# Loading x at once, warming TensorE, spreading the scores later and moving a bias, in a two-layer graph attention kernel

## The chip, the cores and the metric

The kernel runs on one NeuronCore of a Trainium2 chip. The metric is the device time of one execution in microseconds; lower is better. Changes of less than about 0.2% (3 us) can't be told from none here.

## The reference

Two graph attention layers over 8192 nodes with 128 features, each followed by a residual and a layer norm. The adjacency is a dense 8192 x 8192 int32 array of which about 0.4% is set.

```python
h = node_features @ W.T + b_W
a1, a2 = (a_vec[:D_OUT], a_vec[D_OUT:])
e = (h @ a1)[:, None] + (h @ a2)[None, :] + b_a[0]
e = jnp.where(e > 0, e, 0.2 * e)
scores = jnp.where(adjacency_matrix > 0, e, jnp.float32(NEG_INF))
attention = jax.nn.softmax(scores, axis=1)
h_prime = attention @ h
...
x = _layernorm(x + _L0_gnn_ref(...), axis=-1)
x = _layernorm(x + _L1_gnn_ref(...), axis=-1)
```

The second layer has no slope: its scores are `s_src[:, None] + s_dst[None, :] + b_att`, with the same mask and softmax.

## The kernel before, in words

The 8192 rows are 64 tiles of 128. Since the score is a sum of a row part and a column part, and the slope only asks for its sign, the softmax is a product of two 0/1 masks (edge with a positive sum, edge with a negative sum) with two weighted copies of h, `wts_pos` and `wts_neg` (each tile has a high and a low half in fp16, and a denominator column). TensorE multiplies masks by weights, 128 matmuls a tile (64 node tiles, two kinds; line 1156, and line 1209 for tiles 0 and 1). Every engine runs a program of its own that is written out by hand; semaphores order them.

**Features.** x is read in 16 chunks of 512 nodes. SP loads a chunk into one of four slots (lines 294 to 306; from the fifth on it waits until a slot's transposes are done), with the four quarters of adjacency tile 0 between them. On TensorE, `transpose_x` (line 1112) turns a chunk with four transposes, ACT copies it out (`copy_xT`, line 461), `make_h` (line 1124) multiplies it by W and the two score vectors, and `spread_s2` (line 1135) spreads the column scores over all partitions, one chunk behind; ACT copies those into `s2_row` (line 465). The score vectors come from two small products (lines 1102 and 1103) that wait for three constants on ACT's queue. DVE (`take_h`) copies the scores (line 657), adds the bias b0 to h (line 660), and takes the largest value of the chunk (line 710); at chunks 10 and 12 it also compares half of tile 0's row with its threshold (line 721).

**Weights.** POOL reduces the maxima over partitions (line 1069), DVE forms scales, and then eight groups of eight node tiles are weighted, from the last group to the first. DVE makes the products for `wts_pos` and for three of eight groups of `wts_neg` (line 264); ACT makes the other five (`y_neg`, line 524). ACT then makes the high halves (line 274), DVE the low halves (line 280). TensorE sums h over the nodes first (line 1198), since `wts_neg` lies over h; each high half of `wts_neg` waits for its part of that. Beside this run the masks of the first tiles: ACT makes edge flags from the int32 adjacency (`make_present`, line 475) and the signs of half the row (`make_signs`, line 483); DVE compares the other half (`make_branch`, line 673), joins (`make_edges_low` line 682, `make_edges_high` line 690) and packs them (`make_codes`, lines 699 and 704). SP transposes the packed words by DMA (line 328) and DVE unpacks two masks from them (`make_masks`, line 789). As soon as groups are ready, TensorE multiplies shares (16 matmuls, one group) of tile 0, and between the last ones those of tile 1:

```python
beside = {5: (0, 1, 2), 6: (3, 4, 5), 7: (6, 7)}
...
    pe.wait_ge(lo_pos, n + 1)
    pe.wait_ge(lo_neg, n + 1)
    share(0, n).then_inc(shares_done, 1)
```

The masks of tile 2 are made one quarter after the other as the shares of tile 0 end.

**The loop over tiles.** For tile t, TensorE multiplies; between its matmuls it turns the finished first-layer row of tile t-2 and makes the second layer's features of it (lines 1165 and 1171), for which ACT copies the turned row (line 514). DVE makes the masks of tile t+1, packs t+2, folds tile t-1 (`fold_tile`, line 831 on: adds the residual `x_res` and takes statistics), compares t+3, and normalises (line 851) once POOL has the inverse deviation (`inverse_std`, lines 1072 and 1074). POOL also sums the second layer's features (`add_h`, line 1078). SP loads the residual of tile n (line 319) behind the store of tile n+1's words. ACT makes flags and signs of tile t+3. The second layer follows with the same adjacency words, and no int32 loads.

## Time and profile before

| | us |
|---|---|
| median of 3 runs | 1489.86 (1488.16 to 1489.89) |
| the profiled execution's own time | 1489.88 |
| span in its profile, first to last instruction | 1488.1 |
| TensorE busy (matmuls) | 1442.9 (97% of the span) |
| DVE busy | 1222.7 (82%) |
| ACT busy | 923.5 (62%) |
| POOL busy | 257.3 (17%) |

The span is the profiled execution from its first to its last instruction; its time is 1.8 us longer. Busy time is that of an engine's instructions; matmuls overlap one another, so a busy TensorE isn't one at its peak. PEclk is the clock that TensorE was granted, as a part of the full one. The chain of waits is the chain of work that ended last, followed back from the end of the stretch: at each step to what released it. "Idle before" is an engine's idle time ahead of a group of instructions, with what ended it.

### The profile page before, as it was taken

How to read it: one execution, taken by the hardware profiler on the slowest of the kernel's cores; microseconds unless marked ns; L12 is line 12 of the kernel's file. 1: busy time of each engine (PE TensorE's matmuls, PEld its weight loads, DVE VectorE, ACT ScalarE, POOL GpSimd, SP SyncE). 2: the span in 40 equal slices, each digit the busy share in tenths (PEclk: the TensorE clock that was granted, in tenths of full speed). 3: DMA queues.
4: the chain of work that ended last, by engine and by line, in shares of the span. 5: the costliest groups of instructions: out<-in, count | busy, mean ns of one | idle time of the engine just before them, and what ended most of it. 6: DMA issues, size and time to landing. Idle time of an engine off the chain costs nothing.

```text
span 1488.1 us, 36363 instructions
## 1 busy us (share of the span) xinstructions
PE 1442.9 (97%) x12874; PEld 1269.7 (85%) x12874; DVE 1222.7 (82%) x2796; ACT 923.5 (62%) x853; POOL 257.3 (17%) x327
## 2 busy tenths in 40 slices
PE   8669999999999999999999999999999999999998
PEld 7557888888888888888888888888788888888886
DVE  5989898888888889888888888877777777777775
ACT  6999888888888888888888888863001000010000
POOL 0002121212212122121222212121110001000010
PEclk9889999999999999999999999999999999999999
DMA  8579999999999999999999999951211111111110
GB/s 274 176 244 351 338 353 345 330 353 339 337 346 314 360 329 362 340 324 357 339 345 327 352 332 350 318 152 51 64 55 56 59 53 55 55 54 58 53 55 23
DMA packets 173626, 348.85 MB, mean 234 GB/s; under 512 B 78752, under 2 KB 124448, under 8 KB 140832
## 3 DMA queue, kind: packets, MB, share of 16 engines
q1 hardware_dynamic: 172592, 348.24, 71.8%
q10 hardware_dynamic: 1008, 0.26, 0.1%
q8 instruction: 16, 0.26, 0.1%
q14 instruction: 10, 0.08, 0.0%
HBM read 302.32 MB, written 29.36 MB: 223 GB/s over the span
## 4 chain that ended last, share of the span: by engine, by line
PE 90%; DVE 5%; ACT 2%; DMA 1%; issue 1%; POOL 1%; ACTq 0%; DVEq 0%; POOLq 0%
PE psum L1156 57%; PE psum L1246 30%; PE psum L1171 1%; ACT present L475 1%; PE psum L1124 1%; PE psum L1209 1%; DMA adj_in<-in_adj 1%; DVE masks L789 0%; PE psum L1165 0%; DMA b_sb<-in_b_col 0%; ACT edges L483 0%; PE psum L1112 0%; DVE edges L699 0%; DVE scratch L264 0%; DVE edges L690 0%
## 5 line engine op out<-in xcount | busy, mean ns | idle before, releaser
L1156 PE MATMUL psum<-wts_neg,masks 128*128 128x258 f16 x3968 | 883.3, 274 | 0.0
L1156 PE MATMUL psum<-wts_pos,masks 128*128 128x258 f16 x3968 | 883.2, 273 | 0.0
L475 ACT ACTIVATE present<-adj_in,sig_bias 128x2048 fp8e3<-128x2048 int32 x256 | 503.9, 1991 | 3.2 <-issue 1.9
L1156 PEld LDWEIGHTS psum<-wts_pos,masks 128*128 128x128 fp8e4 x3968 | 387.4, 98 | 50.2
L1156 PEld LDWEIGHTS psum<-wts_neg,masks 128*128 128x128 fp8e4 x3968 | 386.2, 97 | 51.2
L1246 PE MATMUL psum<-s_row,masks 128*128 128x258 f16 x3584 | 412.5, 273 | 2.9 <-DVE masks L789 2.9
L1246 PEld LDWEIGHTS psum<-s_row,masks 128*128 128x128 fp8e4 x3584 | 349.7, 98 | 55.5 <-issue 3.4
L1072 POOL TENSOR_TENSOR veps<-mv,eps 128x1 f32<-128x1 f32 x128 | 152.1, 1189 | 1145.9 <-DVE mv L845 1145.9
L789 DVE TENSOR_SCALAR masks<-words 128x1024 uint16<-128x1024 uint16 x768 | 269.1, 419 | 76.0 <-DMA words<-codes 37.7
L483 ACT ACTIVATE edges<-s_row,neg_thr 128x2048 int8<-128x2048 f32 x128 | 255.1, 1994 | 54.7 <-DVE codes L704 54.7
L632 ACT ACTIVATE acc<-psum,scale_first 128x258 f32<-128x258 f32 x64 | 30.5, 477 | 402.9 <-PE psum L1246 396.4
L673 DVE TENSOR_SCALAR edges<-s_row,thr 128x4096 uint8<-128x4096 f32 x63 | 148.1, 2351 | 0.1
L851 DVE TENSOR_SCALAR scratch<-scratch,mv,rstd 128x128 f32<-128x128 f32 x128 | 53.2, 416 | 75.7 <-POOL rstd L1074 70.1
L699 DVE SCALAR_TENSOR_TENSOR edges<-edges 128x1024 uint32<-128x1024 uint32 x64 | 78.5, 1226 | 6.6
L962 DVE SCALAR_TENSOR_TENSOR words<-present 128x1024 uint16<-128x1024 uint16 x64 | 78.1, 1220 | 1.2
L690 DVE SCALAR_TENSOR_TENSOR edges<-edges,present 128x1024 uint32<-128x1024 uint32 x64 | 77.8, 1216 | 0.6 <-ACT present L475 0.6
L682 DVE TENSOR_TENSOR edges<-present,edges 128x1024 uint32<-128x1024 uint32 x64 | 77.6, 1213 | 0.0
L1074 POOL TENSOR_TENSOR rstd<-veps,minus_half 128x1 f32<-128x1 f32 x128 | 72.0, 562 | 10.0
L1246 PE MATMUL psum<-wts_neg,masks 128*128 128x258 f16 x512 | 67.3, 273 | 0.0
L831 DVE TENSOR_TENSOR scratch<-acc 128x258 f32<-128x258 f32 x128 | 53.8, 420 | 10.5 <-ACT acc L633 8.0
L1209 PE MATMUL psum<-wts_neg,masks 128*128 128x258 f16 x128 | 35.0, 311 | 23.1 <-DVE wts_neg L280 11.5
L1246 PEld LDWEIGHTS psum<-wts_neg,masks 128*128 128x128 fp8e4 x512 | 49.9, 98 | 7.3
(146 smaller groups left out, 884.9 us busy)
## 6 DMA issues: line engine op xcount, KB each, us to landing
adj_in<-in_adj SPq DMA_DIRECT2D x256, 1024.0 KB, 6.8
words_dram<-words SPq DMA_DIRECT2D x64, 256.0 KB, 6.2
present<-words_dram SPq DMA_DIRECT2D x64, 256.0 KB, 2.6
xh_dram<-scratch SPq DMA_DIRECT2D x64, 128.0 KB, 6.3
masks<-in_x SPq DMA_DIRECT2D x16, 256.0 KB, 4.4
x_res<-in_x SPq DMA_DIRECT2D x64, 64.0 KB, 5.8
x_res<-xh_dram SPq DMA_DIRECT2D x64, 64.0 KB, 1.8
out<-scratch SPq DMA_DIRECT2D x64, 64.0 KB, 1.6
```

The lines of the kernel that those rows point to most:

```text
L475: nc.scalar.activation(present[:, q, :].bitcast(FLAG), adj_in[:, q, :], ACT.Sigmoid, bias=sig_bias[:, 0:1], scale=64.0, saturate=False).th ...
L483: nc.scalar.activation(edges[:, q, :].bitcast(I8), s2_row[:, q * CH:(q + 1) * CH], ACT.Sign, bias=neg_thr[:, ds(t, 1)]).then_inc(signs_mad ...
L673: nc.vector.tensor_scalar(edges[:, 0:2, :].rearrange("p q c -> p (q c)"), s2_row[:, 0:2 * CH], thr[:, ds(t, 1)], NEG_BYTE, ALU.is_gt, ALU. ...
L682: nc.vector.tensor_tensor(to, present[:, 0:2, :].rearrange("p q c -> p (q c)").bitcast(U32), to, ALU.bitwise_and).then_inc(edges_low, 1)
L690: nc.vector.scalar_tensor_tensor(to, to, POS_BITS, present[:, 2:4, :].rearrange("p q c -> p (q c)").bitcast(U32), ALU.bitwise_xor, ALU.bit ...
L699: nc.vector.scalar_tensor_tensor(of[:, 0], of[:, 1], 2, of[:, 0], ALU.logical_shift_left, ALU.bitwise_or).then_inc(pairs_made, 1)
L789: return nc.vector.tensor_scalar(dst[:, QK * q:QK * (q + 1)].rearrange("p k i -> p (k i)").bitcast(U16), src.rearrange("p k i -> p (k i)") ...
L962: nc.vector.scalar_tensor_tensor(flat, words_in[:, b, :], 1, words_in[:, b, :], ALU.logical_shift_right, ALU.bitwise_or).then_inc(any_made, 1)
L1072: nc.gpsimd.tensor_tensor(veps[:, :], mv[:, b, 1:2], eps[:, :], ALU.add).then_inc(veps_s, 1)
L1074: nc.gpsimd.tensor_tensor(rstd[:, b:b + 1], veps[:, :], minus_half[:, :], ALU.pow).then_inc(done, 1)
L1156: last = nc.tensor.matmul(acc_ps[b][kind][:, 0:COLS], stationary(masks[:, b, kind], j), wts[:, j, :], start=(n == 0), stop=(n == TILES - 1))
L1246: done = nc.tensor.matmul(to[:, 0:COLS], stationary(mask, j), wts[:, j, :], start=(j == GJ * first), stop=(j == GJ * last + GJ - 1))
```

## The change

All 16 chunks of x have a place of their own, in the memory of `wts_pos`, and SP loads them without waits, six ahead of the adjacency's first quarter and four after each of the first two; w0 and the score vectors are loaded by SP ahead of x. TensorE first does nine products of a zeroed tile. The product with b0 and the score constant are made later (TensorE at chunk 9, DVE at chunk 10) and no longer lie ahead of the features. h is stored without its bias; DVE copies nine chunks of it and ACT seven, and POOL adds b0 to the residual instead (`add_bias`). All score spreading follows the last feature product; ACT copies three chunks of it before the exponentials and thirteen after them. Tile 0's comparison, signs, last flags and edges move into the weights' part, and the order there shifts by one step; DVE makes five groups of negative products and ACT three. The mean over nodes no longer waits for the second layer's constants.

```diff
-        x_in = masks[:, 1]...[:, 0:XSLOTS * XT * D].rearrange("p (b k d) -> p b k d", b=XSLOTS, k=XT)
+        x_in = wts_pos[:, :, :]...[:, 0:TILES * D].rearrange("p (b k d) -> p b k d", b=CHUNKS, k=XT)
...
-        neg_on_dve = (0, 3, 6)
+        neg_on_dve = (0, 1, 3, 4, 6)
+        h_on_dve = (1, 3, 4, 5, 8, 9, 12, 13, 14)
+        squares = scratch[:, 1, 6 * D:7 * D]
...
-        xT_ps, s2_ps, small_ps, mean_ps = bank[0:2], bank[6:8], bank[7], bank[5]
+        xT_ps, s2_ps, small_ps, mean_ps = (bank[0], bank[1], bank[6]), bank[6:8], bank[7], bank[5]
...
 SP
-            load_x(0)
-            load_x(1)
-            for c in range(2, CHUNKS):
-                load_x(c)
-                if c % 3 == 2 and c // 3 < QUARTERS:
-                    q = c // 3
-                    sp.dma_start(adj_in[:, q, :], adj_v[0, 0, :, q, :]).then_inc(adj_landed[q], 16)
+            for dst, src in ((w0_sb[:, :], w0), (a12_sb[:, :], a12)):
+                sp.dma_start(dst, src).then_inc(const_in, 16)
+            load_x(0, 6)
+            for q in range(QUARTERS):
+                sp.dma_start(adj_in[:, q, :], adj_v[0, 0, :, q, :]).then_inc(adj_landed[q], 16)
+                load_x(6 + 4 * q, min(10 + 4 * q, CHUNKS))
...
 ACT
-            for c in range(CHUNKS):
-                copy_xT(c)
-                if c >= 4:
-                    copy_s2(c - 4)
-                if c % 3 == 0 and c >= 6:
-                    make_present(c // 3 - 2, 0)
+            for c in range(CHUNKS + 3):
+                if c < CHUNKS:
+                    copy_xT(c)
+                if c >= 3 and c - 3 not in h_on_dve:
+                    copy_h(c - 3)
+                if c in (6, 10, 14):
+                    make_present(c // 4 - 1, 0)
             nc.scalar.activation(veps[:, :], sig_bias[:, 0:1], ACT.Exp)
-            for c in range(CHUNKS - 4, CHUNKS):
+            for c in range(3):
                 copy_s2(c)
             act.wait_ge(bias_ready, 1)
...
-            act.wait_ge(s2_copied, CHUNKS)
-            make_signs(2, 0)
-            make_signs(3, 0)
+            for c in range(3, CHUNKS):
+                copy_s2(c)
...
             flags_beside = (
+                ((S_, 2, 0), (S_, 3, 0), (P_, 3, 0)),
                 ((P_, 0, 1), (P_, 1, 1)), ((S_, 2, 1), (P_, 2, 1)), ((S_, 3, 1), (P_, 3, 1)),
                 ((P_, 0, 2), (P_, 1, 2)), ((S_, 2, 2), (P_, 2, 2)), ((S_, 3, 2), (P_, 3, 2)),
-                ((P_, 0, 3), (P_, 1, 3)), ((S_, 2, 3), (P_, 2, 3)))
+                ((P_, 0, 3), (P_, 1, 3)))
...
 DVE
+            nc.vector.memset(rep[:, :], 0.0).then_inc(dve_const, 1)
...
-                nc.vector.tensor_tensor(
-                    h_all[:, c * XT:(c + 1) * XT, :].rearrange("p (n k) d -> p n k d", n=2), h_ps(c % 2)[:, :, :, 0:D],
-                    b0_row[:, :].unsqueeze(1).unsqueeze(1).to_broadcast([P, 2, 2, D]), ALU.add).then_inc(h_out, 1)
+                if c in h_on_dve:
+                    nc.vector.tensor_copy(h_all[:, c * XT:(c + 1) * XT, :].rearrange("p (n k) d -> p n k d", n=2),
+                                          h_ps(c % 2)[:, :, :, 0:D]).then_inc(h_out_dve, 1)
...
             for c in range(CHUNKS):
                 take_h(c)
...
-                if c in (10, 12):
-                    dve.wait_ge(h_added, 1)
-                    dve.wait_ge(s2_copied, CHUNKS // 2)
-                    half = c // 2 - 5
-                    nc.vector.tensor_scalar(edges[:, half, :], s2_row[:, half * CH:(half + 1) * CH], thr[:, 0:1],
-                                            NEG_BYTE, ALU.is_gt, ALU.add).then_inc((branch_half, branch_made)[half], 1)
+                if c >= 1:
+                    largest_h(c - 1)
+                if c == 10:
+                    score_constant()
+            largest_h(CHUNKS - 1)
...
-            make_edges_low(0)
+            dve.wait_ge(h_rhs_ready, 4)
+            thresholds(0, TILES)
...
             row_exponents()
+            dve.wait_ge(h_added, 1)
+            dve.wait_ge(s2_copied, CHUNKS // 2)
+            make_branch(0)
             for n in range(NG):
...
-                if n == 0:
-                    make_edges_high(0)
-                    make_codes(0)
-                if n == 2:
+                if n in (0, 2, 5):
+                    make_edges_low((0, 2, 5).index(n))
+                if n == 3:
                     make_masks(0)
-                if n in (1, 3, 6):
-                    if n > 1:
-                        make_edges_high(n // 3)
-                        make_codes(n // 3)
-                    make_branch(1 + n // 3)
-                if n in (2, 4, 7):
-                    make_edges_low((2, 4, 7).index(n) + 1)
-                if n == 5:
+                if n in (1, 4, 7):
+                    make_edges_high(n // 3)
+                    make_codes(n // 3)
+                    make_branch(n // 3 + 1)
+                if n == 6:
                     dve.wait_ge(lo_neg, early)
                     make_masks(1)
...
+            make_edges_low(3)
             dve.wait_ge(later_in, 16 * LATER)
-            nc.vector.tensor_tensor(b0_row[:, :], w1_sb[:, :], w1_sb[:, :], ALU.mult).then_inc(squared, 1)
+            dve.wait_ge(lo_pos, NG)
+            nc.vector.tensor_tensor(squares, w1_sb[:, :], w1_sb[:, :], ALU.mult).then_inc(squared, 1)
...
-                fold_tile(fold, t - 1, 1 - n % 2, cst[:, 5:6], acc_copied, x_res_landed[(n - 1) % 2],
-                          16 * (u + (n - 1) // 2 + 1), stats_made)
+                fold_tile(fold, t - 1, 1 - n % 2, cst[:, 5:6], acc_copied, x_biased, t, stats_made)
...
 POOL
+            def add_bias(n, u=0):
+                b = n % 2
+                pool.wait_ge(x_res_landed[b], 16 * (u + n // 2 + 1))
+                nc.gpsimd.tensor_tensor(x_res[:, b, :], x_res[:, b, :], b0_row[:, :], ALU.add).then_inc(x_biased, 1)
...
                     t = 2 * u + k + 1
+                    add_bias(k + 2, u)
                     inverse_std(t, 1 - k, stats_made, veps_made, rstd_made)
                     add_h(t - 1, k)
...
 TensorE
+            pe.wait_ge(dve_const, 1)
+            for _ in range(WARM):
+                nc.tensor.matmul(warm_ps[:, 0:P], rep[:, :], rep[:, :], start=True, stop=True)
+            score_weights()
             pe.wait_ge(eye_in, 16)
-            for c in range(CHUNKS + 3):
+            for c in range(CHUNKS + 2):
                 if c < CHUNKS:
                     transpose_x(c)
-                if c == 1:
-                    small_products()
-                if 2 <= c < CHUNKS + 2:
+                if c >= 2:
                     make_h(c - 2)
-                if c >= 3:
-                    spread_s2(c - 3)
+                if c == 9:
+                    score_biases()
+            for c in range(CHUNKS):
+                spread_s2(c)
...
-            pe.wait_ge(later_in, 16 * LATER)
-            pe.wait_ge(h_out, CHUNKS)
+            for c in (CHUNKS - 2, CHUNKS - 1):
+                wait_h(pe, c)
```

`WARM` is 9 and `CONSTS` is 2. On ACT's queue the identity is followed by W transposed, the column of b0, the score's constant and the row of b0.

## Rows read from the trace of the kernel before

**Rows 1.** Busy time of each engine in three stretches, granted clock, DMA share.

```profile
core 0: us, PE busy (x) PEld busy (x) DVE busy (x) ACT busy (x) POOL busy (x), PEclk, DMA share, GB/s
...
142.40:146.10 3.70, 0.30 (x4) 0.02 (x2) 3.42 (x10) 2.65 (x4) 0.00 (x0) 0.90 1.09 441
146.10:152.20 6.10, 6.10 (x28) 4.42 (x29) 2.98 (x6) 6.10 (x5) 3.18 (x3) 0.50 1.12 309
152.20:980.00 827.80, 827.80 (x7519) 733.48 (x7518) 725.52 (x1497) 719.24 (x516) 187.12 (x171) 1.00 1.02 336
```

**Rows 2.** Chain of waits, 0 to 52 us: start us, us, what.

```profile
2.16 6.68 DMA b_sb<-in_b_col
...
10.85 1.82 PE psum L1124 x8
...
21.24 0.44 PE psum L1112 x4
21.67 0.90 PE psum L1124 x8
...
34.20 0.61 DVE wts_neg L660
...
34.83 0.69 DVE chunk_max L710
...
36.83 1.28 DVE edges L721
...
42.19 0.21 DVE cst L735
...
45.28 1.23 DVE scratch L264
...
50.19 1.22 DVE scratch L264
```

**Rows 3.** Chain of waits, 100 to 150 us.

```profile
102.58 8.98 PE psum L1209 x80
...
145.79 0.25 ACT rep L514
```

**Rows 4.** Busy time in two stretches; DMA share and GB/s are the last columns.

```profile
18.00:22.00 4.00, 4.00 (x39) 4.00 (x38) 3.33 (x8) 3.16 (x5) 0.00 (x0) 1.00 1.03 396
...
10.00:30.00 20.00, 20.00 (x157) 19.88 (x157) 13.94 (x35) 13.14 (x20) 0.00 (x0) 1.00 0.88 307
```

**Rows 5.** Groups of ACT, 44 to 112 us: xcount | busy us, mean ns | idle before.

```profile
L475 ACT ACTIVATE present<-adj_in,sig_bias 128x2048 fp8e3<-128x2048 int32 x12 | 23.6, 1988 | 0.0
...
L274 ACT ACTIVATE wts_pos<-scratch 128x1024 f16<-128x1024 f32 x8 | 8.4, 1052 | 0.4 <-DVE wts_neg L280 0.3
...
L475 ACT ACT_TABLE_LOAD x1 | 1.3, 1283 | 0.0
```

**Rows 6.** Instructions of ACT in order of time, 39 to 42 us: start us, us.

```profile
40.27 1.11 ACT L465 COPY s_row<-psum 128x512 f32<-128x512 f32 x2
```

**Rows 7.** Groups of DVE, 45.28 to 102.42 us.

```profile
L264 DVE TENSOR_TENSOR scratch<-wts_neg,vK 128x1024 f32<-128x1024 f32 x8 | 9.7, 1217 | 0.0
L280 DVE SCALAR_TENSOR_TENSOR wts_pos<-wts_pos,scratch 128x1024 f16<-128x1024 f16 x7 | 8.5, 1220 | 0.0
L673 DVE TENSOR_SCALAR edges<-s_row,thr 128x4096 uint8<-128x4096 f32 x3 | 7.1, 2350 | 0.1
...
L690 DVE SCALAR_TENSOR_TENSOR edges<-edges,present 128x1024 uint32<-128x1024 uint32 x3 | 3.7, 1220 | 0.6 <-ACT present L475 0.6
...
L704 DVE SCALAR_TENSOR_TENSOR codes<-edges 128x512 uint32<-128x512 uint32 x3 | 2.1, 692 | 0.1
```

**Rows 8.** POOL and SP in order of time, 168 to 182 us, and the residual's loads, 170 to 980 us.

```profile
170.96 0.36 SPq L319 DMA_DIRECT2D x_res<-in_x  x1
...
176.25 2.28 POOL L1072 TENSOR_TENSOR veps<-mv,eps 128x1 f32<-128x1 f32 x1 [10.02 <-DVE mv L845]
...
179.20 0.46 POOL L1078 TENSOR_TENSOR h_rhs<-h_rhs,scratch 128x128 f32<-128x128 f32 x1
...
DMA to landing us min/median/max: 2.2/5.8/8.6
```

More of the change, by code:

```diff
@@ L282, in low_half, with wait_h @@
                 slot.rearrange("p (j d) -> p j d", d=D), ALU.mult, ALU.add)
+        def wait_h(engine, c):
+            if c in h_on_dve:
+                engine.wait_ge(h_out_dve, h_on_dve.index(c) + 1)
+            else:
+                engine.wait_ge(h_out_act, c + 1 - sum(d < c for d in h_on_dve))
         def stationary(mask, j):
@@ L293, in _, with load_x @@
         def _(sp):
[L294 to L306 removed]
+            def load_x(first, last):
+                for c in range(first, last):
+                    sp.dma_start(x_in[:, c].rearrange("p (k e) d -> p k (e d)", e=2), x_chunks[c]).then_inc(
+                        x_in_landed[c], 16)
+            for dst, src in ((w0_sb[:, :], w0), (a12_sb[:, :], a12)):
[4 more added lines that the diff above has]
+                load_x(6 + 4 * q, min(10 + 4 * q, CHUNKS))
             for dst, src in ((w1_sb[:, :], w1), (b1_row[:, :], b1.to_broadcast([P, D])),
@@ L1078, in add_h @@
                 nc.gpsimd.tensor_tensor(hsum[:, :], hsum[:, :], xh[:, b, D:2 * D], ALU.add).then_inc(hsum_added, 1)
+            def add_bias(n, u=0):
+                b = n % 2
+                pool.wait_ge(x_res_landed[b], 16 * (u + n // 2 + 1))
+                nc.gpsimd.tensor_tensor(x_res[:, b, :], x_res[:, b, :], b0_row[:, :], ALU.add).then_inc(x_biased, 1)
+            pool.wait_ge(bias_in, 16 * BIASES)
+            for t in range(2):
+                add_bias(t)
             pool.wait_ge(hsum_done, 1)
@@ L1098, in _, with score_weights, score_biases @@
         def _(pe):
-            def small_products():
+            def score_weights():
                 pe.wait_ge(const_in, 16 * CONSTS)
-                nc.tensor.matmul(small_ps[:, 0:2], w0_sb[:, :], a12_sb[:, :], start=True, stop=True)
+                nc.tensor.matmul(small_ps[:, 0:2], w0_sb[:, :], a12_sb[:, :], start=True, stop=True).then_inc(
+                    small_done, 1)
+            def score_biases():
+                pe.wait_ge(bias_in, 16 * BIASES)
+                pe.wait_ge(h_rhs_ready, 1)
                 nc.tensor.matmul(small_ps[:, 2:4], b0_sb[:, 0:1].to_broadcast([P, P]), a12_sb[:, :], start=True,
@@ L1227, in _ @@
             pe.wait_ge(squared, 1)
-            nc.tensor.matmul(square_ps[:, 0:D], ones[:, :], b0_row[:, :], start=True, stop=True).then_inc(squares_summed, 1)
+            nc.tensor.matmul(square_ps[:, 0:D], ones[:, :], squares, start=True, stop=True).then_inc(squares_summed, 1)
             for t in range(2, 5):
```

82 lines of the change are left out of this document (42 added, 40 removed).

## Prediction

> **What bounds the kernel now.** I read the stages first (busy time by window), then the chain of waits through the opening, then the groups of DVE and ACT inside it. From 152 us to 980 us TensorE is busy in all of 827.8 us at the full clock, while DVE has about 1.7 us idle for each of the 58.7 tiles in it (7519 matmuls, 128 a tile) [rows 1]. So the middle is bound by TensorE, and an edit before it is worth what it moves the moment from which TensorE runs without a pause. That moment comes late, and there is one more pause behind it: 3.4 us idle at 142.4 us, then 6.1 us at the granted clock 0.50, the lower level, which at half speed loses another 3.0 us [rows 1].
>
> Ahead of it the features set the pace. The first feature matmul starts at 10.85 us because the products with the attention vectors wait for b0's column, the fourth of ACT's small loads, 6.68 us under way; four of them then take 1.82 us, against 0.90 us once the clock is up [rows 2]. A chunk costs TensorE 0.44 (transposes of x) + 0.90 + 0.44 (spreading the scores, a like row) = 1.78 us. From about 31 us it is DVE that is late: 0.61 us to add the bias, 0.69 us for the maximum, and two halves of tile 0's threshold comparison at 1.28 us put in between. The last maximum ends at 42.19 us and the first weight product starts at 45.28 us, 3.1 us of serial constants later; the third product starts at 50.19 us, so denominators and row exponents take some 2.5 us beside two products [rows 2]. I call that start T0. From T0 DVE is the busy engine up to 102.4 us, when the seventh group of weights is ready; TensorE begins its last unbroken run at 102.58 us: five shares (a share is 16 matmuls, an eighth of a tile) in 8.98 us, so 1.80 us a share. Seven shares are left, so tile 2 starts at about 102.6 + 12.6 = 115.2 us [rows 3], which is T0 + 69.9.
>
> **The features' part.** Removed: the wait for b0's column, the spreading (16 x 0.44 us) and the bias add; DVE keeps nine of the sixteen copies of h, ACT takes seven. On DVE a chunk is 1.4 us where it copies and about 0.8 us where it doesn't, 1.1 on average, so TensorE with 0.90 + 0.44 = 1.34 us is the bound.
> Start: nine warming matmuls at the cold 0.46 us end near 5.2 us; the score product takes 0.6. On SP's queue the two constants now go ahead of x, which costs x two issue slots of about 0.5 us, so x can be turned from about 5.8 us. Three cold groups of transposes (0.88 each) put the first feature matmul at 8.6 us; at the worst it stays at 10.85.
> Run: 16 x 0.90 + 13 x 0.44 + 0.4 for the cold rest = 20.5, end 29.1 us.
> DMA: ahead of the end of the last chunk lie 7.3 MB (4.2 of x, 3.1 of the adjacency). Where DMA had a backlog it moved 396 GB/s, and 307 GB/s over 10 to 30 us, where SP waited for slots [rows 4]. From about 5 us that gives 23.5 or 28.9 us; it is wanted at 25.6. So the cost is between nothing and 3.3 us. I take 0.6, near the first row, since SP no longer waits. End 29.7.
> Tail: score copy 0.1, ACT's copy of h 0.6, maximum 0.7: 31.1 us, and 3.1 of constants: 34.2. Beside it ACT loads its table (1.28 us [rows 5]), copies three score chunks (two in 1.11 us [rows 6]; 0.53 apiece, taken here and below) and makes the exponentials: 34.5. **T0 moves from 45.3 to 34.5, -10.8 us.**
>
> **What is given back in the weights' part.** From T0 DVE took 57.1 us to the seventh group [rows 2, 3]. In the new order the point from which TensorE never waits again is not that group but the masks of tile 1, made one step later (step 6) and before that step's low halves. To there, by the groups of DVE [rows 7]: 57.1; plus two more products for the negative weights 2.4; plus edges of tile 0, which lay under POOL's reduction, 1.2 (an operation of the size of the edges in the rows); less one set of edges and codes, 1.22 twice and 0.69 = 3.1 (three sets before, two now); less the last pair of low halves, 2.4 and 0.3 for their columns; the comparison of tile 0 replaces that of tile 3 (2.35 each). That is 54.9.
> New waits: 13 score copies of 0.53 = 6.9 us now sit on ACT ahead of the first high halves, and behind those the signs and flags of tile 0. ACT's 6.9 + 2.0 (two high halves) + 0.3 + 1.3 (table) + 5.8 (two signs, one flag) = 16.3 [rows 5], from 0.65 before T0: 15.6. DVE comes for them after five products, the 2.5, the comparison, one set of edges and a pair of low halves: 14.8 by the means, 14.0 when the overlap of neighbours (0.08) is taken off. It waits 1.6, where it waited 0.6 for a flag before: 55.9. So TensorE runs from 34.5 + 55.9 = 90.4 us, with ten shares left (three, four and three): 18.0 us, 108.4 us. It pauses some 4 us shortly before; behind the pause at 142 us the granted clock was 0.50 for 6.1 us [rows 1]. I count 1.4 us of such a stretch behind 90.4: 0.7 more. **Tile 2 starts at 109.1 in place of 115.2: -6.1.** The last low halves come in time: 2.7 + 3.1 + 2.35 + 2.7 behind the masks, T0 + 66.8, and TensorE wants them after seven shares, T0 + 68.5.
>
> **The pause at 142 us.** It ends with ACT's copy of the first layer's turned row at 145.79 us [rows 3], which stands behind signs that wait for DVE's codes. DVE is tied to TensorE by the last share of tile 0, so the pause moves with it. ACT stands a little worse: it has 6.9 us of copies more and only two groups of scalings less. With what POOL's add may cost there I count 0.8 us more idle, between none and 2. **Sum -10.8 + 4.7 + 0.8 = -5.3.**
>
> **The steady loop.** POOL now adds b0 to the residual, 0.46 us by its like add, 64 times [rows 8]. The add for tile t+1 stands ahead of tile t's inverse deviation, so DVE's normalisation waits behind a load as well. The load goes out at 170.96 and takes 5.8 us by the median: 176.8, against 176.25, when POOL gets the statistics. It already stays 2.28 us on its first instruction there. So a delay of 0.5 to 1 us, inside DVE's 1.7 us idle: nothing. Other edits (squares in the scratch, small loads moved, TensorE no longer waiting for the later constants before the mean) are off the path: nothing.
>
> The profiled execution took 1489.88 us, the median is 1489.86; 1489.9 - 5.3 = **1484.6 us**. A measurement can tell about 0.2%, 3.0 us.
>
> **Rivals.**
> A. *Features slower than forecast.* DMA gives 307 GB/s, or the warming leaves the clock at the lower level, and two chunks run at half speed as the first did before: +2.7 us either way (the late x is partly absorbed). For it: the small loads of the first 10 us; against: 396 GB/s under backlog. 1487.3 us.
> B. *The clock falls while scores are spread alone.* Before, transposes for the scores lay between matmuls; now 16 groups come in a row, some 8 us. At the lower level a group takes 0.88 us, above ACT's 0.53, so 13 take 4.5 us longer, and DVE's wait of 1.6 grows by that: 1489.1 us. The trace shows no such stretch; up to 42 us transposes and matmuls ran mixed, at 0.44 and 0.90.
> The Trainium skill's "TensorE: Matmul & The Clock Gate" (Part 4, PE-mode transpose) says that transposes don't count as activity for the clock the way matmuls do; by it B is what happens, and the sum would be 1489.1 against 1484.6.
> C. *The gain is used up* by the pause at 142 us and by the later tiles' loads: TensorE starts sooner but waits on DMA, at a share of 1.02 in the middle [rows 1]. Against it: there it kept TensorE busy throughout. 1489.9.
> D. *The pause dissolves*, as DVE and ACT stand better: 3.4 + 3.0 more, 1478 us. Little speaks for it.
> E. *Slower: POOL's add stops the loop.* It decides from a delay of 1.7 us a tile at DVE's normalisation; each further 0.1 costs 58.7 x 0.1 = 5.9 us. The longest landing is 8.6 us [rows 8], 2.8 above the median; if that became usual and the delay were 1.9, 1484.6 + 11.8 = 1496 us. For it: landing and statistics nearly coincide. Against: only some tiles, and later masks are made a tile ahead.
>
> **How the numbers follow.** Forecast 0.60, its own range 1482 to 1487; A 0.14, B 0.09, C 0.05, D 0.06, E 0.06. Faster by over 0.2% (below 1486.9): forecast, D, and a third to a half of A: 0.72. Within: the rest of A, B and C: 0.22. Slower: 0.06. The range 1480.0 to 1489.2 leaves out E, most of D and C, and single cases at the ends.
>
> **What would show it.** Right: first weight product near 34.5 us, no spreading before the last feature matmul, DVE waiting about 1.6 us for tile 0's flags, TensorE unbroken from about 90 us, the pause again with some 4 us of idle, ending near 140.5. Wrong: a T0 above 37, score transposes at 0.88 us a group, masks of tile 1 past 92 us, or more than 1.7 us a tile of DVE waiting for POOL.

## The result, and the profile after

The change makes the kernel slower: **1494.09 us** median (1491.83 to 1496.66, nine runs) against 1489.86 (nine runs beside them), ratio **1.0035 [1.0025, 1.0044]**, about 4 to 5 us. The forecast was 1484.6 us, range 1480.0 to 1489.2. The profiled execution took 1494.82 us with a span of 1493.0; before they were 1489.88 and 1488.1.

| moment, us | before | forecast | after |
|---|---|---|---|
| first feature matmul | 10.85 | 8.6 | 11.16 |
| last maximum ends | 42.2 | 31.1 | 35.6 |
| first weight product (T0) | 45.28 | 34.5 | 39.4 |
| DVE's wait for tile 0's flags | 0.6 | 1.6 | 4.9 |
| masks of tile 1 | 90.1 | 90.4 | 98.7 |
| ACT's copy that ends the pause | 145.79 | near 140.5 | 149.73 |
| time of the run | 1489.9 | 1484.6 | 1494.8 |

The opening is 5.9 us shorter up to T0, not 10.8, and what follows T0 gives back 9.8 us up to the end of the pause, not 5.5. Here is the chain of waits of the changed kernel from 0 to 125 us (start us, us, what), the answer to [rows 2, 3]:

```profile
2.64 7.36 DMA wts_pos<-in_x
...
11.16 1.73 PE psum L1150 x8
12.89 0.85 PE psum L1138 x4
13.75 1.19 PE psum L1150 x8
...
21.76 0.44 PE psum L1138 x4
22.20 0.89 PE psum L1150 x8
...
29.19 1.07 PE psum L1150 x8
...
30.45 0.60 DVE wts_neg L672
...
34.34 0.58 ACT wts_neg L474
34.94 1.28 ACT L507
...
42.27 0.64 PE psum L1161 x4
42.93 0.63 ACT s_row L479
43.56 0.14 issue
...
56.11 2.01 ACT present L489
...
58.22 1.24 DVE edges L715
...
98.75 16.33 PE psum L1240 x128
```

Four things are to be read in it. The chain starts with a load of x (its third chunk), 7.36 us under way; TensorE waits for it and then runs the first groups slowly (four matmuls in 1.73 us, 0.89 later on). With the matmuls of chunk 12, which end at 30.26 us, the chain leaves TensorE: DVE copies chunks 12, 13 and 14 one after the other and has no pause up to the last maximum. Behind the features the scores show a pattern of 0.64 + 0.63 + 0.14: transposes into a bank, ACT's copy out of it, and the hand-over, one after the other. And the flags of tile 0 (present L489) end a wait of DVE. DVE's waits between 30 and 62 us, changed kernel (line waited for: us in total, times, longest):

```profile
DVE edges L715 <- ACT present L489: 4.9, 1, 4.9
DVE vK L777 <- ACT v L512: 1.6, 1, 1.6
```

The start of the features, the spreading of the scores and the stretches that answer to [rows 1] (changed kernel, busy time by window, columns as in [rows 1]):

```profile
4.00:6.00 2.00, 0.96 (x9) 0.91 (x9) 0.16 (x1) 0.65 (x2) 0.00 (x0) 1.00 0.60 139
8.35:14.19 5.84, 5.26 (x23) 4.86 (x24) 0.17 (x1) 1.58 (x3) 0.00 (x0) 0.50 0.98 347
...
38.49:41.48 2.99, 2.99 (x13) 2.26 (x14) 2.52 (x4) 2.09 (x5) 0.00 (x0) 0.50 0.01 5
41.48:47.78 6.30, 5.50 (x38) 3.87 (x39) 6.06 (x15) 5.48 (x9) 0.00 (x0) 0.99 0.01 3
98.75:103.00 4.25, 4.25 (x20) 2.99 (x21) 4.14 (x6) 2.50 (x5) 0.00 (x0) 0.50 0.74 276
...
145.93:150.03 4.10, 0.28 (x4) 0.01 (x1) 3.82 (x10) 2.53 (x4) 0.01 (x1) 1.00 1.00 406
...
160.00:980.00 820.00, 819.34 (x7437) 725.38 (x7436) 720.81 (x1483) 714.85 (x514) 208.87 (x228) 1.00 1.02 337
```

The middle is still TensorE's: 819.34 of 820 us busy. So most of the loss is made ahead of it: of the 4.9 us between the two spans, 3.9 lie ahead of the copy that ends the pause. The pause is there again (4.10 us), and it ends as before with ACT's copy of the turned row, behind signs that waited for DVE's codes (ACT in order of time, changed kernel: start us, us):

```profile
147.82 2.00 ACT L497 ACTIVATE edges<-s_row,neg_thr 128x2048 int8<-128x2048 f32 x1 [1.57 <-DVE codes L729]
149.73 0.24 ACT L527 COPY rep<-psum 128x128 f32<-128x128 f32 x1
```

### The profile page after: what moved, and what is told of

It is laid out like the page before. It is cut to its first block, busy times and chain, and to the rows that moved or that the text cites. A ratio compares the mean times of both kernels' runs of the same rounds, so it can differ in the third digit from the quotient of the medians.

```text
span 1493.0 us, 36478 instructions
## 1 busy us (share of the span) xinstructions
PE 1448.2 (97%) x12892; PEld 1271.6 (85%) x12892; DVE 1223.3 (82%) x2789; ACT 922.1 (62%) x844; POOL 282.0 (19%) x391
## 4 chain that ended last, share of the span: by engine, by line
PE 83%; DVE 8%; issue 3%; DMA 3%; ACT 2%; POOL 1%; SPq 0%; DVEq 0%; ACTq 0%; POOLq 0%
PE psum L1187 49%; PE psum L1277 30%; DVE masks L804 2%; DMA words<-codes 1%; PE psum L1240 1%; PE psum L1150 1%; PE psum L1202 1%; DVE edges L724 1%; POOL veps L1086 1%; DVE edges L715 1%; DMA wts_pos<-in_x 0%; DMA adj_in<-xh_dram 0%; PE psum L1138 0%; PE psum L1161 0%; PE psum L1196 0%
## 5 line engine op out<-in xcount | busy, mean ns | idle before, releaser
L1187 PE MATMUL psum<-wts_neg,masks 128*128 128x258 f16 x3968 | 882.3, 273 | 0.0
L489 ACT ACTIVATE present<-adj_in,sig_bias 128x2048 fp8e3<-128x2048 int32 x256 | 504.1, 1992 | 2.9 <-DMA adj_in<-in_adj 1.6
L1086 POOL TENSOR_TENSOR veps<-mv,eps 128x1 f32<-128x1 f32 x128 | 137.5, 1074 | 523.6 <-DVE mv L860 523.4
L1097 POOL TENSOR_TENSOR x_res<-x_res,b_row 128x128 f32<-128x128 f32 x64 | 42.1, 659 | 622.2 <-DMA x_res<-in_x 622.2
L1277 PE MATMUL psum<-wts_neg,masks 128*128 128x258 f16 x512 | 67.3, 273 | 0.0
```

What stands on the lines that cost most here:

```text
L489: nc.scalar.activation(present[:, q, :].bitcast(FLAG), adj_in[:, q, :], ACT.Sigmoid, bias=sig_bias[:, 0:1], scale=64.0, saturate=False).th ...
L1086: nc.gpsimd.tensor_tensor(veps[:, :], mv[:, b, 1:2], eps[:, :], ALU.add).then_inc(veps_s, 1)
L1187: last = nc.tensor.matmul(acc_ps[b][kind][:, 0:COLS], stationary(masks[:, b, kind], j), wts[:, j, :], start=(n == 0), stop=(n == TILES - 1))
L1277: done = nc.tensor.matmul(to[:, 0:COLS], stationary(mask, j), wts[:, j, :], start=(j == GJ * first), stop=(j == GJ * last + GJ - 1))
```

## The experiments

All are edits of the changed kernel. A ratio is to the kernel before, run beside them on the same chip; the changed kernel's own is 1.0035.

**The small loads.** The loads of b0's column, ba and b0's row (L462) leave ACT's queue at the start:

```
-  (b0_sb, b0_col, bias_in), (ba_sb, ba, bias_in), (b0_row, b0, bias_in)   # ACT, first thing
+  if c == 3: load_biases()                                               # ACT, behind copy_xT(3)
```

> The three small loads of b0 and ba leave ACT's queue at the start and are issued by ACT after the fourth copy of a transposed chunk (L465). Theory (their many small packets share the DMA engines with x from 3 to 8 us and so delay the first chunks): x's chunks 0 to 2 land by about 4.5, 5.4 and 6.3 us instead of 5.74, 8.3 and 10.0, TensorE keeps its high clock from the warming products on, the first feature matmul comes at 7 to 8 us instead of 11.16, the first weight product at 36 to 37 us instead of 39.38, and the kernel takes 2 to 3.5 us less than the changed kernel. Rival 1 (x itself is as slow, whatever stands beside it): landings and time within 0.5 us of the changed kernel's. Rival 2 (the chain of the features is bound by DVE and ACT behind the first chunks): the first feature matmul comes 3 us earlier, but the last maximum and the first weight product move by less than 1 us.

Measured: 1490.14 us, ratio 1.0010 [1.0000, 1.0020], some 3.7 us less than the changed kernel. The loads between 3 and 8 us, changed kernel (packets and rate; then by queue: packets, MB, share of the 16 DMA engines; q1 is SP's queue, q10 ACT's):

```profile
DMA packets 1207, 0.85 MB, mean 170 GB/s; under 512 B 339, under 2 KB 1207, under 8 KB 1207
...
q1 hardware_dynamic: 828, 0.80, 59.5%
q10 hardware_dynamic: 379, 0.04, 5.7%
```

and in this run:

```profile
DMA packets 1575, 1.58 MB, mean 316 GB/s; under 512 B 90, under 2 KB 1567, under 8 KB 1567
...
q1 hardware_dynamic: 1572, 1.58, 105.7%
```

379 packets with 0.04 MB on ACT's queue halve what SP's queue moves. Without them chunks 0 to 2 land at 4.65, 5.35 and 6.66 us (5.74, 8.3 and 10.0 with them), and the first feature matmul starts at 7.19 us, at the full clock (1.06 us for four in the list of instructions, where the changed kernel took 1.94). Rival 1 falls. But the last maximum came only 1.0 us and T0 0.8 us earlier, T0 at 38.55 instead of 36 to 37. That is about what rival 2 said, though its reason is the smaller part: the small packets now meet chunks 5 to 9, each adjacency quarter stands ahead of the chunks issued behind it, and TensorE waits for x up to 22.0 us (five waits, 2.7 us in all), and once 0.9 us for ACT's copy of h. So the mechanism held and its yield at T0 was forecast too high.

**Four banks for the scores.**

```
-  s2_ps = bank[6:8];                             spread_s2(c) waits for s2_copied >= c - 1
+  s2_ps = (bank[6], bank[7], bank[0], bank[1]);  spread_s2(c) waits for s2_copied >= c - 3
```

> The spread scores go round four PSUM banks instead of two. Theory (with two banks, transposes and copies wait for each other in turn, 0.71 us a chunk): the thirteen copies behind the exponentials come at ACT's own pace of 0.53 to 0.63 us, 6.9 to 8.2 us instead of 9.7, and DVE's wait for tile 0's last flags falls from 4.94 us to 2.5 to 3.5; tile 1's masks, and the time, come 1.5 to 2.5 us earlier. Rival (DVE's wait is replaced by another, since ACT has the same work in front of it): the copies end earlier, but tile 1's masks stay within 0.7 us of 98.70 us and the time within 0.7 us.

Measured: 1489.53 us, 1.0003 [0.9994, 1.0012], 4.8 us less than the changed kernel by the ratios, twice what was expected. Chain of waits of this run, 30 to 56 us:

```profile
38.87 5.09 ACT s_row L479 x10
```

ACT now copies without a break, 0.51 us a chunk, where the changed kernel took 1.41 for two. DVE's groups, 36 to 60 us, this run (the last column is the idle time before them):

```profile
L715 DVE SCALAR_TENSOR_TENSOR edges<-edges,present 128x1024 uint32<-128x1024 uint32 x1 | 1.2, 1225 | 1.6 <-ACT present L489 1.6
```

The wait is 1.6 us: the forecast's own number. Tile 1's masks stand at 95.3 us, 3.4 earlier at the same T0 (39.42). The rival falls. The clock, too, stayed up (this run, by window):

```profile
36.88:43.95 7.07, 6.07 (x48) 4.90 (x49) 5.51 (x22) 7.07 (x17) 0.00 (x0) 1.00 0.07 28
```

**Without the warming products** (`WARM = 9` to `WARM = 0`).

> The nine warming products are left out. Theory (the clock they raise is lost again while TensorE waits for x, 8.4 to 14.2 us): the first feature matmul comes within 0.5 us of 11.16 us, the first weight product within 0.5 us of 39.38 us, no difference in time. Rival (the warming is worth what it was meant to be): the clock rises later, the run of chunks begins slow, and the first weight product comes 1 to 2 us later.

Measured: 1493.54 us, 1.0027 [1.0016, 1.0038]. First feature matmul at 11.20 us, T0 at 39.20: as the theory said, the warming is worth nothing here, since x is not there to use it and in the changed kernel the clock is down at 0.50 from 8.35 us on (the window above). What it is worth with the small loads late, no run shows.

**Without POOL's add** (the calls of `add_bias` go, the fold waits for `x_res_landed`, and the first layer's output lacks b0).

> POOL adds no bias to the residual any more, and the fold waits for the landed residual itself, as in the kernel before (the first layer's b0 is left out of the output). Theory (POOL's add lies inside its idle time and its result is early): the steady loop keeps its pace, the time falls by less than 1 us. Rival (the add holds up the fold or the loop's other engines): the time falls by 3 us or more, and the distance between the statistics of tile 4 and tile 60 shrinks by as much.

Measured: 1493.06 us, 1.0027 [1.0017, 1.0037]. From the statistics of tile 4 to those of tile 60 it is 805.8 us here, 806.6 with the add and 806.0 in the kernel before. POOL's groups of the changed kernel, 150 to 980 us (busy us, mean ns | idle before):

```profile
L1086 POOL TENSOR_TENSOR veps<-mv,eps 128x1 f32<-128x1 f32 x58 | 119.4, 2058 | 67.6 <-DVE mv L860 67.5
L1097 POOL TENSOR_TENSOR x_res<-x_res,b_row 128x128 f32<-128x128 f32 x58 | 35.6, 614 | 543.5 <-DMA x_res<-in_x 543.5
```

Each add waits for its load, 543.5 us in all, and the deviation behind it still comes in time. Rival E of the prediction falls. What may be left to the add, 0.8 us over these 56 tiles and some 1 us of time, can't be told from none: the same distance is 805.5 to 807.8 us in the kernels that have the add.

**Both edits together** (loads behind the fourth copy, four banks).

> Both edits together: the three small loads behind the fourth copy of a transposed chunk, and four banks for the spread scores. Theory (two separate losses in one chain, T0 and DVE's wait): first weight product at 38.5 to 39 us, tile 0's last flags at 54 us, tile 1's masks at 94 to 95 us; the time is 1488 to 1489.5 us, 5 to 6 us under the changed kernel. Rival (one loss hides the other; ACT's flags of tile 3, which end the chain in the run with four banks, become the bound): within 0.7 us of the run with four banks alone, 1489.5 us.

Measured: **1486.72 us, 0.9986 [0.9976, 0.9996]**: the sign turns. That is 7.3 us less than the changed kernel by the ratios, somewhat under the 3.7 + 4.8 of the single edits; the two losses are separate ones in one chain, and the rival falls. The time is under the 1488 to 1489.5 us of the expectation. In the profiled execution x did better than expected (chunk 10 at 20.17 us, 21.98 with the loads late alone): T0 36.14, tile 1's masks 92.11. Chain of waits of this run, 60 to 150 us, and its windows:

```profile
92.16 16.18 PE psum L1246 x128
```

```profile
92.16:96.00 3.84, 3.84 (x18) 2.68 (x19) 3.73 (x6) 2.05 (x5) 0.00 (x0) 0.50 0.83 307
```

The eight shares still take 16.18 us instead of 14.4, since the first 18 matmuls run at the lower clock. The pause ends at 142.97 us.

**The small loads still later** (behind `copy_xT(12)`; `score_biases` and `score_constant` behind the last chunk; three banks, since the fourth then holds the score constants).

> The small loads leave ACT only after the thirteenth copy, when x has almost all landed; the products and sums of the score constant move behind the last chunk, and the spread scores go round three banks (6, 0 and 1). Theory (in the run with the loads behind the fourth copy, their packets held up chunks 5 to 9 instead of 0 to 2, and TensorE waited in the middle): chunks 0 to 5 land at 4.6 to 8.8 us and chunk 9 by 14.5, TensorE has no pause over 0.5 us between 8 and 26 us, the last maximum ends at 31 to 32.5 us (forecast for the changed kernel: 31.1; measured there: 35.56), the first weight product starts at 35 to 36.5 us, tile 1's masks stand at 91 to 92.5 us, and the time is 1485 to 1487.5 us. Rival (TensorE's clock or DVE's 1.33 us a chunk holds the run at its length, or ACT's flags of tile 3 take over as the bound): the last maximum comes early, but the time stays within 1 us of the run with four banks alone, 1489.5 us.

Measured: 1487.36 us, 0.9985 [0.9976, 0.9994], at the upper end of the expectation, and with the widest scatter (1483.60 to 1492.47). The profiled execution is the slowest of them and shows what held it up. Its chain of waits between 20 and 40 us:

```profile
24.34 13.38 DMA b_row<-in_b
```

The last maximum ended at 32.64 us, 0.1 past the range expected, but T0 came at 40.99, since the score constant waits for all three loads and the row took 13.38 us beside tile 1's adjacency on SP's queue. A load behind which a chain waits is no better placed late than early, if a long one runs beside it.

**Only the two loads of 4-byte packets late, the row early.**

> Only the column of b0 and the single number ba (128 packets of 4 bytes each) go behind the fourth copy; b0 as a row (128 packets of 512 bytes) stays at the start on ACT's queue. Theory (it is the count of small packets, not their bytes, that takes the DMA engines' turns): the row's 128 packets cost about as much as each of the others' 128, so chunk 2 lands between the two runs' values, at 7.5 to 9 us (6.66 without any of the three, 10.0 with all). Rival (only the packets of 4 bytes are slow): chunk 2 lands within 0.4 us of 6.66 us.

Measured: 1492.74 us, 1.0021 [1.0012, 1.0031]; chunk 2 at 8.66 us, inside the theory's range. But chunk 0 came at 7.34, later than with all three loads early (5.74), which an equal price for each packet doesn't give. By queue, 3 to 7 us, this run:

```profile
q1 hardware_dynamic: 674, 0.66, 52.4%
q10 hardware_dynamic: 144, 0.07, 20.6%
```

The row alone (packets of 512 bytes, one source read by all partitions) holds x back by 2.7 us at its first chunk (4.65 with none of the three). It is issued earlier here, too (1.67 us; 2.65 in the changed kernel), so it meets chunk 0, where it met the next ones there. So neither the count of packets nor their size explains it alone.

**Exponentials ahead of the copies.** As in the run with both edits, with one score copy ahead of the exponentials instead of three (`for c in range(3)` to `copy_s2(0)`).

> The run with the loads behind the fourth copy and four banks, and in addition the exponentials behind one score copy instead of three. Theory (DVE waits for tile 0's last flags, which ACT makes after the same sixteen copies either way): the first weight product starts about 1.0 us earlier, at 35.1 us, DVE's wait for the flags grows from 1.6 to 2.6 us, tile 1's masks stay within 0.5 us of 92.11 us and the time within 0.8 us of 1486.7 us. Rival (what the first weight product gains goes through to the end): tile 1's masks and the time come 1 us earlier.

Measured: 1487.97 us, 0.9993 [0.9984, 1.0002], no gain. From the last maximum to T0 it took 2.3 us instead of 3.3, and DVE's groups (36 to 60 us) show where that went:

```profile
L720 DVE SCALAR_TENSOR_TENSOR edges<-edges,present 128x1024 uint32<-128x1024 uint32 x1 | 1.2, 1226 | 2.6 <-ACT present L493 2.6
```

1.6 became 2.6, as expected, and from T0 to tile 1's masks it took 57.0 us instead of 56.0. (The absolute moments are later here: chunk 10 of x landed 2.3 us later than in the run with both edits.)

**Four edits at once**: the small loads on SP's queue behind x, one copy ahead of the exponentials, chunk 15 copied by DVE, and tile 0's last flags made beside the features (the score constant then comes behind the features, and the scores have three banks):

```
+  for dst, src in (b0_col, ba, b0 row): sp.dma_start(...)   # SP, behind the last chunk of x
-  for c in range(3): copy_s2(c)
+  copy_s2(0)
+  if c == 15: make_present(3, 0)                            # ACT, behind copy_xT(15)
-  h_on_dve = (1, 3, 4, 5, 8, 9, 12, 13, 14)
+  h_on_dve = (1, 3, 4, 5, 8, 9, 12, 13, 14, 15)
```

> Four edits at once, to see whether the chain up to tile 1's masks can be shortened further: the small loads go on SP's queue behind the last chunk of x, with the score constant behind the features and three banks for the scores (6, 0, 1); the exponentials stand behind one score copy instead of three; DVE takes chunk 15 out of PSUM, and ACT makes tile 0's last flags (quarter 3) in the gap behind its last copy of x. Theory (each of the waits that the run with both edits still shows, 1.3 us of TensorE for chunk 10, 1.0 us of the exponentials behind copies, 1.6 us of DVE for the last flags, is on the chain): first weight product at 34 to 35 us (36.14 there), tile 1's masks at 88.5 to 90.5 us (92.11 there), the time 1483 to 1485.5 us. Rival (from here ACT's flags of tile 3 or TensorE's shares set the end of the stretch): tile 1's masks come early, but the time stays within 0.8 us of 1486.7 us.

Measured: **1483.72 us, 0.9969 [0.9957, 0.9981]**, 5 us below the kernel before. T0 at 34.78 and tile 1's masks at 89.20 us, both as expected, as is the time. What each of the four brought, this run doesn't tell. ACT around the pause, this run:

```profile
138.20 2.00 ACT L500 ACTIVATE edges<-s_row,neg_thr 128x2048 int8<-128x2048 f32 x1 [1.11 <-DVE codes L733]
140.11 0.24 ACT L531 COPY rep<-psum 128x128 f32<-128x128 f32 x1
```

**The scores back among the features.** As with the loads behind the fourth copy, `spread_s2(c - 3)` and `copy_s2(c - 4)` in the loops over chunks again, all features copied by DVE, one bank for the scores.

> One part of the change undone: the scores are spread among the features again (the spreading of chunk c behind the features of chunk c, one bank, ACT copying the scores and DVE all features out of PSUM), with the small loads behind the fourth copy as in the run with both edits. Theory (TensorE is busy through the run of chunks, so each spreading of 0.44 us lengthens it; the price is more than the copies behind the features cost): a chunk takes 1.75 to 1.85 us instead of 1.34, the last maximum ends at 37 to 39 us (32.81 there), the first weight product starts at 40 to 42 us, tile 1's masks stand at 94 to 97.5 us, and the time is 1488.5 to 1492 us, so moving the scores back was worth 2 to 5 us once its banks were four. Rival (DVE's wait for the flags and ACT's thirteen copies cost as much as the moved work): tile 1's masks within 1 us of 92.11 us and the time within 1 us of 1486.7 us.

Measured: 1496.85 us, 1.0050 [1.0037, 1.0064]; last maximum at 45.2 us, T0 at 47.43. Slower than either side said, by the one bank, as its chain of waits shows, 10 to 45 us:

```profile
31.38 0.62 ACT s_row L483
32.01 0.14 issue
32.14 0.62 PE psum L1163 x4
32.77 0.45 PE psum L1142 x4
...
33.72 0.62 ACT s_row L483
```

A chunk takes 33.72 - 31.38 = 2.34 us, in one ring: the spreading (L1163) waits for the score copy of the chunk before, the next transposes of x (L1142) stand behind it on TensorE, and ACT copies those (the 0.5 us left out here) ahead of the next score copy. So this run doesn't tell what the part is worth. The next one does: two banks for the scores, the score constants in spare columns of bank 5 and made within chunk 9.

> The scores spread among the features again, as in the run before, but with two banks for the scores (6 and 7) in place of one, so that a spreading need not wait for the copy of the chunk before it. Theory (the 2.34 us a chunk of that run came from the one bank; TensorE's own work of 1.78 us sets the pace): last maximum at 37 to 39 us, first weight product at 40 to 42 us, tile 1's masks at 94 to 97.5 us, time 1488.5 to 1492 us. Rival (the pace comes from ACT, which copies x, scores and flags, whatever the banks): last maximum still past 42 us and the time past 1494 us.

Measured: 1486.71 us, 0.9987 [0.9977, 0.9997], **the same as the run with both edits** (0.9986). Its chain of waits, 10 to 60 us:

```profile
27.36 0.89 PE psum L1157 x8
28.25 0.44 PE psum L1166 x4
28.69 0.45 PE psum L1143 x4
...
38.99 1.22 DVE scratch L270
```

TensorE sets the pace with 1.78 us a chunk, as the theory says, and the last maximum, at 36.80 us, ends 4.0 us later than in the run with both edits. But T0 comes only 2.9 us later (38.99), with few copies left ahead of the exponentials, and tile 1's masks 1.1 us later (93.24), with no copies ahead of the flags. So the theory was right on the features and wrong on the time: moving the scores behind the features, with the copies of h that go to ACT for it, is worth nothing that these times can tell, even with four banks (in the two traces the copy that ends the pause comes 1.6 us later here, 144.53 against 142.97). As far as these runs tell, the gain over the kernel before comes from the other edits.

**TensorE kept busy ahead of tile 1's masks** (both edits, and 10, 14 and 6 products of ones in TensorE's waits).

> The run with both edits (loads behind the fourth copy, four banks), and in addition TensorE fills its waits ahead of tile 1's masks with products of ones into a bank that nobody reads: 10 ahead of the fifth share of tile 0, 14 ahead of the sixth, 6 ahead of the wait for the masks. Theory (TensorE's clock falls in these waits, and the first 18 matmuls behind the masks run at 0.50: 16.18 us for eight shares where 14.4 were forecast): the eight shares behind the masks take 14.3 to 14.7 us at the granted clock 1.00, tile 1's masks stay within 0.3 us relative to the first weight product, and the time falls by 0.5 to 1.8 us. Rival (DVE's last low halves end the shares anyway): the shares run at full clock, but the last one ends at the same distance from tile 1's masks, 16.2 us, and the time stays.

Measured: 1487.36 us, 0.9991 [0.9982, 1.0000]. The windows of the eight shares and of the pause, this run, and the copy at its end:

```profile
92.75:106.74 13.99, 13.99 (x128) 12.36 (x128) 13.78 (x22) 12.22 (x11) 0.00 (x0) 1.00 0.74 248
137.88:143.91 6.03, 0.28 (x4) 0.01 (x1) 5.62 (x14) 4.10 (x4) 1.37 (x1) 0.76 0.99 401
```

```profile
143.61 0.25 ACT L533 COPY rep<-psum 128x128 f32<-128x128 f32 x1
```

The clock half of the theory holds (13.99 us at 1.00 against 16.18, even less than expected), and the time half doesn't: the two microseconds turn up in the pause, 6.03 us against 4.1 in the run with both edits (139.20 to 143.27). It was not DVE's last low halves, as the rival had it, but the copy that ends the pause.

**One table for all of it.** ACT's copy at the end of the pause, against the span of the same execution:

| kernel | T0 | tile 1's masks | copy | span | span less copy |
|---|---|---|---|---|---|
| before | 45.28 | 90.14 | 145.79 | 1488.1 | 1342.3 |
| changed | 39.38 | 98.69 | 149.73 | 1493.0 | 1343.3 |
| small loads late | 38.55 | 97.78 | 147.91 | 1488.0 | 1340.1 |
| four banks | 39.42 | 95.32 | 145.29 | 1486.5 | 1341.2 |
| both | 36.14 | 92.11 | 142.97 | 1483.0 | 1340.0 |
| both, kept busy | 36.66 | 92.69 | 143.61 | 1485.9 | 1342.3 |
| four edits | 34.78 | 89.20 | 140.11 | 1483.6 | 1343.5 |
| two banks, among features | 38.99 | 93.24 | 144.53 | 1488.0 | 1343.5 |

The copy moves by 9.6 us between the kernels, what comes behind it by 3.5. The six kernels left out fit in: their copies lie between 145.31 and 153.76 us, their last columns between 1341.3 and 1343.3. What an edit ahead of the pause is worth is what it does to that copy. But one trace stands for each kernel here, and executions of one kernel differ by several us, so not every difference of medians shows: the small loads late took 3.7 us off the time, and 1.8 off the copy.

The last column has an order, too, and the clock gives it. At the change of layers TensorE waits 2.9 to 3.0 us for DVE's masks in all fourteen traces (the kernel before, the changed one and the twelve runs). In nine of them the granted clock falls behind that wait, in five it doesn't. The changed kernel, then the run with both edits:

```profile
1043.00:1062.00 19.00, 16.10 (x130) 13.05 (x128) 13.64 (x41) 2.95 (x8) 2.21 (x6) 0.91 0.20 56
```

```profile
1043.00:1062.00 19.00, 16.10 (x145) 13.82 (x144) 15.07 (x43) 2.22 (x6) 1.79 (x5) 1.00 0.22 64
```

A mean clock of 0.91 over 19 us costs, by this estimate, 1.7 us. With the clock at 1.00 there (small loads late, four banks, both, the row early, one bank among the features) the last column is 1340.0 to 1341.5, in the other nine 1342.3 to 1343.5. These single traces don't tell whether that goes with the kernel or with the execution.

## Why the prediction was wrong

The forecast had the copy near 140.5 us; it came at 149.73, 9.2 us later, and the time was 9.5 us above the forecast. The 9.2 split into the steps of the prediction like this:

1. **"The first feature matmul at 8.6 us": 11.16, +2.6.** The first step that failed. It counted SP's issue slots and TensorE's cold groups and left out what ACT's small loads do to x, though the kernel before shows b0's column 6.68 us under way [rows 2], and rival A had named them. With the loads late the matmul came at 7.19: the step's other terms were, if anything, too careful. At T0 that edit gave 0.8 us by itself and 3.3 with four banks (39.42 to 36.14), as x came later or sooner behind the adjacency.
2. **"Run: 20.5 us, DMA 0.6, tail": +1.9.** From the first feature matmul to the last maximum 24.4 us, forecast 22.5. A chunk at full clock cost 0.44 + 0.89, as forecast. But the clock that the warming had raised was lost while TensorE waited for x, and the first groups took 1.73 + 0.85 + 1.19 instead of 0.90 + 0.44 + 0.90, 1.5 us, of which the forecast had allowed 0.4. Another 0.8 is DVE's. The prediction took its 1.1 us a chunk "on average" and so TensorE as the bound; but three of the last four chunks are DVE's to copy, at some 1.3 us each, and from the end of chunk 12's matmuls (30.26) to the last maximum it took 5.3 us, where the forecast's terms give 4.5. It is 5.3 with the small loads late, and with both edits, too. As much as the 0.6 for DMA went into other short waits here; in the runs with the loads late TensorE lost 1.5 to 3.4 us to chunks of x behind the adjacency quarters, so it was too little there.
3. **"Tail to T0": +0.4**, since the third of the score copies ahead of the exponentials waited 0.3 us for its bank. Together +4.9: T0 at 39.4.
4. **"13 score copies of 0.53 us = 6.9 us": +3.3.** The second step that failed, and the dearer one for how easy it was to see: with two banks, transposes and copies take turns, 0.64 + 0.63 + 0.14 for every two chunks, and the clock was down for three groups behind a wait of TensorE (2.99 us from 38.49, instead of 1.9). DVE waited 4.9 us instead of 1.6, and 4.9 to 5.0 in all five traces with two banks and the scores behind the features. With four banks the same sum gives 5.09 us for ten and a wait of 1.6: the terms were right, the condition under which they hold was missing.
5. **"The pause": +1.0.** From T0 to the copy 106 us were forecast; 110.35 less the 3.3 of step 4 is 107.0. In the five traces with that wait of DVE it is 108.6 to 111.5 from T0 to the copy, so 1.0 is within their scatter.
6. **"Ten shares ... 0.7 more"** was undersized: of the last eight, 4.25 us ran at 0.50 and they took 16.33 us, 1.9 over 8 x 1.80. By the run with TensorE kept busy this cost nothing in the end, since the pause took it. The prediction carried it into its sum through the start of tile 2; the right place to sum at was the copy.

Right were the chunk's price on TensorE, the weights' part once its wait is set aside (T0 to masks 59.3 less 3.3 is 56.0; forecast 55.9), POOL's add, and that the pause moves with T0. The 3.1 us of constants, carried over from the kernel before, were too many, which did no harm: with one copy ahead of the exponentials they took 2.3 us, and in the changed kernel ACT's exponentials end that stretch. With the two failed conditions mended, the flags moved and ACT's work behind the features cut, the kernel runs in 1483.72 us, with T0 and the copy (34.78 and 140.11) where the forecast had put them. Since the forecast had none of these edits, that is in part luck.

Of the rivals, A was the one that happened, at nearly twice its size, with step 4 on top: by its clock and by the small loads that it named, not by DMA at 307 GB/s, which moved 383 GB/s from 10 to 30 us in the changed kernel. B came true for three groups: TensorE started the spreading behind a wait at 0.50, about 1 us of the 3.3 by estimate (2.99 less 1.9). It was not the transposes that held the clock down: it rose to 0.99 at 41.5 us while nothing else ran on TensorE, and with four banks 7.07 us of them alone ran at 1.00. The rule of the Trainium skill, "TensorE: Matmul & The Clock Gate", Part 4 (PE-mode transpose), by which transposes don't count as activity for the clock as matmuls do, is not what these rows show; the measurement decides. C and D did not come: TensorE was busy for 819.34 of 820 us in the middle, and the pause stayed. E, the slower rival, had the sign by another mechanism: the run without POOL's add is as slow as the changed kernel, within what can be told.

Left open: what in the row of b0 holds x back, and why the clock falls at the change of layers in some traces and not in others, behind the same wait.

## What to carry to other kernels

When a stage is taken apart and run one operation after the other, price it with its buffers: copies run at their own pace only if the producer has a bank to spare, and two banks turned 0.51 us a chunk into 0.71 on the chain. Price a chunk on the engine that has the last of them in a row, not by its mean. Look for the one event behind which the rest has nearly a fixed length (here ACT's copy at the end of the pause), and sum an edit's worth there; what is gained on an engine that waits for it anyway, as with the shares at full clock, is not gained. And loads that nobody needs early do not belong in front of the load that everybody waits for, however small they are.

## What the runs showed of the hardware

- 0.04 MB in small packets on ACT's queue brought SP's queue from 316 to 160 GB/s (0.80 MB in 5 us) between 3 and 8 us, although the 16 DMA engines were busy only 59.5% + 5.7% of that time (105.7% in the run without them). The Trainium skill, "DMA: Bandwidth & Descriptors" (Queues, rings and completion order), says that each DMA engine serves its queues in turn, packet by packet. By turns alone one would expect the engines to stay busy, so these rows ask for something more, which no run here names.
- One load of 64 KB took 7.2 us beside x and 13.38 us beside tile 1's adjacency, for the same 128 packets.
- TensorE's granted clock rose from 0.50 to 0.99 within a stretch of transposes alone (38.49 to 47.78 us), and was at 0.50 for the 18 matmuls behind TensorE's wait for tile 1's masks in the run with both edits; thirty short products in the waits ahead kept it at 1.00 there.
- Behind one and the same wait of 2.9 to 3.0 us (for DVE's masks, at the change of layers) TensorE's clock fell in nine traces and stayed in five: 0.91 from 1043 to 1062 us in the changed kernel, 1.00 in the run with both edits. What follows the pause is 2.0 us longer in the mean of the nine than in that of the five.
